# Layer-norm factors of a two-layer graph network split between GpSimd and VectorE, with later stages and unrolled panel loops

## The edit

The nine small GpSimd instructions of a layer norm's factors become one, the power; adding epsilon and the Newton step go to VectorE. GpSimd's low halves of pass 2, the constant term `t1` of pass 1, the affine step of pass 2 and the bias of pass 3 go to VectorE too. The edge weights use fewer instructions. In pass 1 the transpose of a panel's normalised rows is one slot later, and its relu and layer-2 products come a panel later; in pass 2 the stages are put behind other halves, and the last norm of a panel is carried into the next. All panel loops are unrolled in Python. The diff, cut to its core:

```diff
-def panel_loop(eng, steps, per_panel, body):
...
-    with eng.Fori(0, (PANELS - 2) // 2) as pair:
-        for k in range(2):
...
-            body(p, (1 + k) % 2)
...
+def each_panel(body):
+
+    for p in range(PANELS):
+        body(p, p % 2)
...
                 pe.wait_ge(S.u_copied, r + 1)
                 pe.wait_ge(S.xt_copied, r + 1)
-                if isinstance(r, int) and r == PANELS - 1:
+                if not (isinstance(r, int) and r == 0):
                     pe.wait_ge(S.v_done, r)
-                else:
-                    pe.wait_ge(S.slot_dve, r * SLOTS + (SLOTS + 2))
...
+                    if late and q == 1:
+                        stage_layer2(p - 2)
                     if post and q == 2:
                         stage_own(p - 1, 1 - par)
                     if post and q == 3:
                         stage_layer1(p - 1)
-                    if post and q == 6:
+                    if post and q == 7:
                         stage_hT(p - 1)
-                    if q == 7 and isinstance(p, int) and p == PANELS - 1:
-                        stage_sums(p)
-                    if post and q == 7:
-                        stage_layer2(p - 1)
-            panel_loop(pe, None, 0, panel)
+            each_panel(panel)
+            stage_sums(PANELS - 1)
...
+                    if late and q == 0:
+                        relus(p - 2)
...
-                    if post and q == 5:
+                    if post and q == 6:
                         normalise(p - 1)
-                    if post and q == 6:
-                        relus(p - 1)
...
-        def layer_norm_factors(pool, steps, out_sem):
...
-            steps.did(pool.tensor_tensor(v, mv[:, :, 1], lnc[:, 0, :], ALU.add))
-            steps.did(pool.tensor_tensor(nm, mv[:, :, 0], lnc[:, 3, :], ALU.mult))
...
-            steps.did(pool.tensor_tensor(y, v, lnc[:, 1, :], ALU.pow))
...
-            steps.did(pool.tensor_tensor(t, y, y, ALU.mult))
...
-            steps.did(pool.tensor_tensor(t, t, lnc[:, 2, :], ALU.add))
...
-            steps.did(pool.tensor_tensor(y, y, t, ALU.mult))
-            steps.settle()
-            pool.tensor_tensor(ln[:, 4, :], nm, y, ALU.mult).then_inc(out_sem, 1)
...
-        def pool_factors1(pool, S, steps, r):
-            pool.wait_ge(S.stats_ready, r + 1)
-            layer_norm_factors(pool, steps, S.factors)
...
+        def pool_root(pool, var_ready, root_ready, n):
+
+            pool.wait_ge(var_ready, n)
+            pool.tensor_tensor(ln[:, 3, :], ln[:, 0, :], minus_half[:, :], ALU.pow).then_inc(root_ready, 1)
...
+        def ln_stats(steps, dve, rows, var_ready):
...
-            last.then_inc(ready, 1)
+                steps.did(dve.bn_aggr(mv[:, b, :], bnst[:, b, :]))
+            steps.settle()
+            dve.tensor_scalar(ln[:, 0, :], mv[:, :, 1], LN_EPS, None, ALU.add).then_inc(var_ready, 1)
+
+        def ln_factors(steps, dve, root_ready, n, factors):
+
+            v, scale, t, y = ln[:, 0, :], ln[:, 1, :], ln[:, 2, :], ln[:, 3, :]
+            dve.wait_ge(root_ready, n)
+            steps.did(dve.scalar_tensor_tensor(t, y, -0.5, y, ALU.mult, ALU.mult))
+            steps.settle()
+            steps.did(dve.tensor_tensor(t, t, v, ALU.mult))
+            steps.settle()
+            steps.did(dve.scalar_tensor_tensor(scale, t, 1.5, y, ALU.add, ALU.mult))
+            steps.settle()
+            dve.scalar_tensor_tensor(ln[:, 4, :], mv[:, :, 0], -1.0, scale, ALU.mult, ALU.mult).then_inc(factors, 1)
...
+            def constants1(rp):
+                steps.settle()
                 for b in range(BLK):
...
-                dve.tensor_copy(blocks(s_all, r), w[:, 0, :]).then_inc(S.edge_ready, 1)
+                    steps.did(dve.scalar_tensor_tensor(t1[:, b, :], bw1B[:, :], st[:, rp, 2, b:b + 1], bs1B[:, :],
+                                                       ALU.mult, ALU.add))
+                steps.settle()
 
             def layer1(r, rp):
-                dve.wait_ge(S.t1_ready, r + 1)
                 for b in range(BLK):
                     dve.wait_ge(S.p12_done, r * BLK + (b + 1))
                     steps.did(dve.scalar_tensor_tensor(z[:, b, :], ps[:, T[b], 0:H], st[:, rp, 0, b:b + 1],
                                                        t1[:, b, :], ALU.mult, ALU.add))
                 steps.settle()
-                for b in range(BLK):
-                    steps.did(dve.tensor_tensor(z[:, b, :], z[:, b, :], ps[:, T[b], H:2 * H], ALU.add))
-                steps.settle()
-                ln_stats(steps, dve, lambda b: z[:, b, :], S.stats_ready)
+                steps.did(dve.tensor_tensor(z[:, :, :], z[:, :, :], ps[:, T[0]:T[0] + BLK, H:2 * H], ALU.add))
+                steps.settle()
+                ln_stats(steps, dve, lambda b: z[:, b, :], S.var_ready)
+
+            def factors1(r):
+                ln_factors(steps, dve, S.root_ready, r + 1, S.factors)
...
                     slot(p, q)
                     if not post and detect and q == 2:
@@ -802,15 +747,19 @@
                         dve_setup_products(dve)
                     if post and q == 1:
                         edge(p - 1, 1 - par)
+                    if late and q == 2:
+                        layer2(p - 2, par)
+                    if post and q == 3:
+                        constants1(1 - par)
                     if post and q == 4:
                         layer1(p - 1, 1 - par)
+                    if post and q == 5:
+                        factors1(p - 1)
                 if post:
                     dve.wait_ge(S.sums_out, p)
...
-                if post and not (isinstance(p, int) and p == PANELS - 1):
-                    layer2(p - 1, 1 - par)
...
-        def low_half(eng, p, h, done, halves):
+        def low_half(eng, p, h):
             eng.wait_ge(loaded[h // 2], (p + PANELS) * 16)
             split_waits(eng, p, h)
             eng.wait_ge(hi2, p * (2 * SLOTS) + (h + 1))
             eng.tensor_tensor(half_of(ml, h), ring[:, h // 2, (h % 2) * HALF:(h % 2 + 1) * HALF],
-                              half_of(mh, h).bitcast(FP32), ALU.subtract).then_inc(done, low_counts(h, halves))
+                              half_of(mh, h).bitcast(FP32), ALU.subtract).then_inc(lo2, 1)
...
-                    if not post and h == 4:
+                    if not post and h == 1:
+                        relus1(PANELS - 2)
+                    if not post and h == 3:
                         copies1(PANELS - 1, 1)
-                    if not post and h == 11:
+                    if not post and h == 9:
                         normalise1(PANELS - 1)
-                    if not post and h == 12:
+                    if not post and h == 10:
                         relus1(PANELS - 1)
+                    if late and h == 1:
+                        norm(p - 2, 1)
                     if post and h == 3:
                         copy_y(p - 1, 1 - par)
-                    if post and h == 8:
+                    if post and h == 11:
                         norm(p - 1, 0)
-                    if post and h == 15:
-                        norm(p - 1, 1)
-            panel_loop2(act, None, 0, panel)
...
-        def pool_affine2(pool, steps, r):
-
-            pool.wait_ge(normed2, r * 2 + 1)
-            steps.did(pool.tensor_tensor(z[:, :, D:2 * D], z[:, :, D:2 * D],
-                                         g2B[:, :].unsqueeze(1).to_broadcast([P, BLK, D]), ALU.mult))
...
-            pool.tensor_tensor(z[:, :, D:2 * D], z[:, :, D:2 * D],
-                               be2B[:, :].unsqueeze(1).to_broadcast([P, BLK, D]), ALU.add).then_inc(affine2, 1)
...
+        def pool_pass2(pool):
+            pool_root(pool, S1.var_ready, S1.root_ready, PANELS)
 
             def panel(p, par):
-                post = not (isinstance(p, int) and p == 0)
-                low_half(pool, p, POOL_HALVES[0], lo2_pool, POOL_HALVES)
-                if not post:
-                    pool_t1(pool, S1, steps1, PANELS - 1, 1)
-                else:
-                    pool_factors2(pool, steps, p - 1, 0)
-                low_half(pool, p, POOL_HALVES[1], lo2_pool, POOL_HALVES)
-                if not post:
-                    pool_factors1(pool, S1, steps1, PANELS - 1)
-                else:
-                    pool_affine2(pool, steps, p - 1)
-                    pool_factors2(pool, steps, p - 1, 1)
-            panel_loop2(pool, steps, PER_POOL2, panel)
-
+                if not (isinstance(p, int) and p == 0):
+                    pool_root2(pool, p - 1, 0)
+                    pool_root2(pool, p - 1, 1)
+            each_panel(panel)
             pool_x2(pool, 0)
+            pool_root2(pool, PANELS - 1, 0)
             pool_x2(pool, 1)
-            pool_factors2(pool, steps, PANELS - 1, 0)
-            pool_affine2(pool, steps, PANELS - 1)
-            pool_factors2(pool, steps, PANELS - 1, 1)
             pool_x2(pool, 2)
+            pool_root2(pool, PANELS - 1, 1)
             pool_x2(pool, 3)
 
...
```

(133 more changed lines are left out.)

158 lines of the change are left out of this document (38 added, 120 removed).

## The program it belongs to

```python
def gnn_layer(h, M, W_in, b_in, W_out, b_out, W_self, b_self, gamma, beta):
    A = M / (jnp.sum(M, axis=0, keepdims=True) + 1e-8)
    mask = A > 1e-6
    W = jnp.where(mask, A, 0.0)
    T = h @ W_in + b_in
    agg = jnp.where(jnp.any(mask, axis=0)[:, None],
                    jnp.einsum('ji,jd->id', W, T) / (jnp.sum(W, axis=0)[:, None] + 1e-8), T)
    out = agg @ W_out + b_out + (h @ W_self + b_self)
    mu, var = mean(out), mean(square(out - mu))             # over the features
    return (out - mu) * jax.lax.rsqrt(var + 1e-5) * gamma + beta

h = relu(gnn_layer(x, adj, ...))                            # 128 -> 256
h = relu(gnn_layer(h, adj, ...))                            # 256 -> 128
x1 = layernorm(x + h)
out1, out2 = mlp3(adj @ x1 * (2 + eps1)), mlp3(adj @ x2 * (2 + eps2))   # three relu layers of 128x128
return layernorm(x1 + concat(out1, out2) @ Wm.T + bm)
```

## The kernel as it stood

| | before |
|---|---|
| time, median of 3 | 1125.27 us (1124.54 to 1126.14) |
| span of the profiled execution | 1119.7 us (its own time was not kept apart from the three) |
| mean granted TensorE clock | 0.930 |
| PE busy | 963.1 us (86%) |
| VectorE (DVE) busy | 789.9 us (71%) |
| ScalarE (ACT) busy | 602.5 us (54%) |
| GpSimd (POOL) busy | 330.8 us (30%), 375 instructions |
| chain that ended last | PE 39%, issue 28%, POOL 21%, DVE 5%, ACT 3% |

### Its profile

One profiled execution on the slowest core, in us unless ns is written; L12 is line 12 of the kernel. 1 busy time (PEld: TensorE's weight loads), 2 busy tenths in 40 slices (PEclk: granted clock), 3 DMA queues, 4 the chain that ended last, 5 costly groups with the idle time before them and its releaser, 6 DMA issues.

```text
span 1119.7 us, 12433 instructions
## 1 busy us (share of the span) xinstructions
PE 963.1 (86%) x3580; PEld 672.9 (60%) x3580; DVE 789.9 (71%) x997; ACT 602.5 (54%) x662; POOL 330.8 (30%) x375
## 2 busy tenths in 40 slices
PE   4989797887979579777787776799999999999996
PEld 1545354454545367556565555677787878777774
DVE  1896685958759487667576678787777777786861
ACT  4869586585856445655556554443434344343433
POOL 3052323413233242566545666200000000011001
PEclk8999898988989789888898888899999999999998
DMA  9995564645650065777787778999979788987900
GB/s 268 372 359 185 160 203 146 234 144 176 204 170 0 12 221 189 254 252 239 252 285 245 253 166 166 203 214 211 217 148 195 163 173 177 178 170 150 206 1 19
DMA packets 235224, 212.18 MB, mean 190 GB/s; under 512 B 8033, under 2 KB 173537, under 8 KB 235185
## 3 DMA queue, kind: packets, MB, share of 16 engines
q1 hardware_dynamic: 224000, 205.55, 69.6%
q10 hardware_dynamic: 10640, 5.31, 1.8%
q0 software_dynamic: 544, 0.86, 0.4%
HBM read 207.49 MB, written 4.19 MB: 189 GB/s over the span
## 4 chain that ended last, share of the span: by engine, by line
PE 39%; issue 28%; POOL 21%; DVE 5%; ACT 3%; SPq 2%; DMA 1%; POOLq 1%; ACTq 0%; DVEq 0%
PE ps L1163 10%; PE ps L1164 10%; PE ps L1169 10%; PE ps L1193 4%; POOL ln L649 3%; POOL ln L646 3%; POOL ml L926 2%; POOL t L666 2%; POOL ln L659 2%; POOL ln L647 2%; PE ps L1200 1%; POOL t L669 1%; POOL ln L661 1%; SPq L424 1%; ACT z L939 1%
## 5 line engine op out<-in xcount | busy, mean ns | idle before, releaser
L562 PE MATMUL ps<-ring,xs 128*128 128x512 f32 x512 | 241.3, 625 | 15.0 <-DMA ring<-in_adj_dram 15.0
L1259 ACT ACTIVATE mh<-ring 128x2048 fp32r<-128x2048 f32 x64 | 122.5, 1914 | 199.7 <-PE ps L1169 198.9
L926 DVE TENSOR_TENSOR ml<-ring,mh 128x1024 fp32r<-128x1024 f32 x112 | 160.9, 1488 | 80.3 <-ACT mh L958 75.7
L1342 DVE TENSOR_TENSOR ml<-ring,mh 128x2048 fp32r<-128x2048 f32 x64 | 148.8, 2325 | 88.8 <-ACT mh L1259 88.8
L562 PEld LDWEIGHTS ps<-ring,xs 128*128 128x128 f32 x512 | 101.5, 203 | 129.9 <-issue 112.1
L958 ACT ACTIVATE mh<-ring 128x1024 fp32r<-128x1024 f32 x128 | 132.1, 1054 | 67.4 <-PE ps L1128 55.0
L1335 DVE STREAM_TRANSPOSE ring<-ring 128x2048 f32<-128x2048 f32 x64 | 147.7, 2307 | 10.9 <-DMA ring<-in_adj_dram 4.7
L620 ACT ACTIVATE junk_a<-ring,nbig 128x2048 int8<-128x2048 f32 x64 | 128.0, 2000 | 11.8 <-DMA ring<-in_adj_dram 7.2
L1123 PE MATMUL ps<-mh,vh 128*128 128x512 f32 x256 | 112.2, 438 | 21.0 <-ACT mh L958 21.0
L1128 PE MATMUL ps<-ml,vh 128*128 128x512 f32 x256 | 93.1, 448 | 40.5 <-POOL ml L926 29.8
L646 POOL TENSOR_TENSOR ln<-mv,lnc 128x4 f32<-128x4 f32 x32 | 35.4, 1107 | 306.1 <-DVE mv L696 306.1
(11 more groups left out here) (158 smaller groups left out, 1362.2 us busy)
## 6 DMA issues: line engine op xcount, KB each, us to landing
ring<-in_adj_dram SPq DMA_DIRECT2D x120, 1024.0 KB, 5.8
ring<-in_adj_dram SPq DMA_DIRECT2D x256, 256.0 KB, 5.2
xp<-in_x_dram SPq DMA_DIRECT2D x16, 256.0 KB, 8.8
xs<-in_x_dram SPq DMA_DIRECT2D x8, 256.0 KB, 10.3
x_rows<-z ACTq DMA_DIRECT2D x8, 256.0 KB, 6.6
self<-in_L_gnn_x_dram SPq DMA_DIRECT2D x16, 128.0 KB, 6.3
ring<-x_rows SPq DMA_DIRECT2D x8, 256.0 KB, 4.6
xp<-x_rows SPq DMA_DIRECT2D x8, 256.0 KB, 6.3
```

Of the source, the lines that this page charges most:

```text
L562: last = pe.matmul(ps[:, par, :], xs[:, k, :], ring[:, q, b * PANEL:(b + 1) * PANEL], start=(k == 0), stop=False, skip_group_check=True)
L926: eng.tensor_tensor(half_of(ml, h), ring[:, h // 2, (h % 2) * HALF:(h % 2 + 1) * HALF], half_of(mh, h).bitcast(FP32), ALU.subtract).then_i ...
L1259: act.activation(pieces(mh, q), turned_slot(q), ACT.Copy).then_inc(hi3, 1)
L1342: dve.tensor_tensor(pieces(ml, q), turned_slot(q), pieces(mh, q).bitcast(FP32), ALU.subtract).then_inc(lo3, 1)
```

## Expected

Passes 1 and 2 were taken as bound by the round trip through GpSimd inside each panel, pass 3 by TensorE. Savings of 42, 42 and about 4 us sum to 88: 1125 - 88 = 1037 us, between 1008 and 1066.

## On the chip

New time over old: 0.895, so faster.

The changed kernel takes 1006.85 us (median of 4, 1005.97 to 1009.13); the kernel before takes 1125.15 us (median of 4). The ratio is 0.895, 95% interval 0.8938 to 0.8963, or 118.3 us less. The predicted 1037 us was 30 us too high, and its range began just above the result.

What follows compares the result with a forecast made beforehand.

Steps and rivals of the forecast that it cites:

- TensorE at about 40 us sets the panel; I take 41.: Pass 1: with both waits removed, TensorE sets the panel at 41 us instead of about 47; seven panels save 42 us.
- VectorE gains about 3 us of work: Pass 1: VectorE, busy 34.1 us a panel before, gains about 3 us, leaving TensorE to set the panel.
- The transfers alone would want about 27 us. I take 29 us.: Pass 2: transfers and VectorE each about 27 us; panel falls from 35 to 29 us, saving 42 us over seven panels.
- 16 cost about 18.4 us: Pass 2: VectorE's 16 low halves a panel, at 1.15 us each with GpSimd quiet, 1.67 when one of GpSimd overlaps.
- The boundary between the passes and the tail give about 4 us more.: Between passes 1 and 2 and at the kernel's end: about 4 us saved beyond the panels' savings.
- The way to end slower: Low halves stay at 1.67 us, pass 2 needs about 36 us a panel, pass 1 gains nothing: 1132 us; slower has chance 0.03.
- 42 + 42 + 4 = 88 us: Whole kernel: savings of 42 us in pass 1, 42 in pass 2, about 4 at the boundary and tail.

## Review

### Why the forecast had the mechanism right and the size too small

**The outcome and its main cause.** The change took 118.3 us off 1125.15. In the profiled runs 62.4 us of it lie in pass 1 and 52.9 in pass 2, and most of both comes from taking work off GpSimd that stood in the round of every panel. With the factors put back on GpSimd, the kernel took 1060.0 us instead of 1006.9, nearly all of it in pass 2 (277.4 us instead of 230.5). With two low halves a panel put back alone it took 1033.8 (pass 2: 257.0). The two are not to be added, 46.9 and 26.5 us being more than the 52.9; and no run put back the affine step or the former places of pass 2, so their shares are open. In pass 1 the later places and the shorter factors stand in for each other: with the places undone alone the kernel took 1007.5 us, the same, and with the factors undone alone pass 1 ended 5.4 us later; with both undone it ended at 341.3 us instead of 314.5, and with the constant term on GpSimd too at 352.1, of the 376.9 before. That is 37.6 of the 62.4 us. The constant term's step is hardly its own length: at equal clock a panel with it on GpSimd takes 0.3 us more, and most of its 10.8 us is TensorE's lower clock. Over all of pass 1, too, part of the gain is the clock and not the waits themselves: TensorE's busy time in a panel fell from 39.9 to 37.7 us, 15 us over seven panels.

**The rest of pass 1.** From 352.1 to 376.9 us are 24.8 us, 3.5 a panel, for which no run was made. The timelines of the two kernels have one turn of each: from the layer-2 result to the variance VectorE takes 25.9 us before and 24.4 in the kernel with early places, factors and constant term on GpSimd, as its edge weights have fewer instructions and its gaps are smaller; GpSimd's factors take 9.2 us before and 6.8 there, where eight small instructions wait for a long addition twice and nine did so three times; from the transposes to the layer-2 result it takes 10.6 and 11.0. Together 3.5 us a panel, as the ends ask, but read from the traces and not tested. Unrolling alone moved the end of pass 1 by 1.0 us, and the time by 7.7 us, so the loops do not explain it.

**"TensorE at about 40 us sets the panel; I take 41."** Right that TensorE would set it, wrong in the size, and this is the larger part of the miss. The 39.9 us were read at a granted clock of 0.89 as if they were work. With the 7.1 us wait gone TensorE is granted 1.00, does the same work in 37.7 us, and the panel takes 38.1. That is 2.9 us less than taken, 2.2 by the clock and the rest slack that was not needed, 20 us over seven panels. That the clock by itself changes the busy time was shown inside one run, the one with the early places, the factors and the constant term on GpSimd: of two panels with the same wait of 3.65 us and the same instructions, one took 41.35 us with the clock at 1.00 and one 44.33 with it at 0.92. The Trainium skill, TensorE: Matmul & The Clock Gate, section "What's actually happening", says that the clock is 1.2 or 2.4 GHz by how busy TensorE has been of late; the traces agree, as the eight transposes took 1.97 us behind the wait of 7.1 us in the kernel before and 1.04 without a wait in the changed one. A wait of 1.28 us a panel left the clock at 1.00.

**"VectorE gains about 3 us of work", in pass 1.** It gained none, 34.9 us a panel before and 34.6 after. It took over the constant term (1.7 us) and the Newton step, but its edge weights got shorter, and its additions, stretched beside GpSimd's work to 2.53 us on average, take 2.29. The forecast did not rest on it, as TensorE sets the panel.

**"The transfers alone would want about 27 us. I take 29 us."** The size was nearly right, the limit was not. A panel of pass 2 takes 27.0 us, but no engine waits for a transfer in five panels of the changed kernel, and the transfer queue waits 114.4 of their 135 us for VectorE to free slots; the DMA share is 0.94. The chain of a panel is 21.0 us of TensorE's products and 5.9 us of VectorE, which puts a low half, the affine step, the residual and the next statistics in a row while TensorE stands 2.3 us. That this comes to the 27 us of the transfers is luck as far as the trace shows; no run tested it. VectorE is busy 25.8 of it, where 27 was forecast. The 2 us too many would be 14 us in seven panels; the pass gave 52.9 us instead of 42, 10.9 more, as its first and last panels gained less.

**"16 cost about 18.4 us", the low halves.** Right: 18.9 us measured, 1.18 each. The reason given, that they are short once GpSimd is quiet, is what the run with two low halves back on GpSimd shows: six of VectorE's took 9.20 us there, with one of GpSimd's beside them, where six alone take 7.0.

**"The boundary between the passes and the tail give about 4 us more."** They gave nothing: +1.3 us from the last product of pass 1 to the first low-part product of pass 2, and -0.7 us from the last low-part product of pass 2 to the end.

**The way to end slower.** It asked that low halves stay crowded at 1.67 us and that waits for GpSimd's power eat the gain of pass 1. Neither came: low halves take 1.18 us, and VectorE does wait for the power in pass 1, but 0.9 us a panel.

The sum in one line: 42 + 42 + 4 = 88 us forecast, 62.4 + 52.9 - 0.6 = 114.7 us in the spans.

### What to carry to other kernels

Where every engine idles somewhere in a panel, as in pass 1 before (TensorE 7.1 us, VectorE 10.8), look for the closed round and count what lies on it; a piece of work on a slow engine costs its whole length there, and moving it to a busier engine can win. Moving stages later and shortening the chain between them are substitutes: try the cheaper one first and expect no sum of the two. When a change removes a wait of TensorE, take its busy time from rows at full granted clock, not from the rows with the wait.

### What the runs showed of the hardware

- A GpSimd instruction on 128x4 elements took 0.20 us beside a VectorE instruction that reads one SBUF tensor, and 2.2 us beside an addition of 2.29 us that reads two. The power took 1.0 us alone, 1.95 beside low halves of 1.2 us, and 2.99 beside an addition of 2.29 us.
- The other way round, a VectorE instruction on 128x4 elements took 2.29 us behind GpSimd's low half of 2.33 us, 0.15 elsewhere.
- With a wait of 3.65 us ahead of a panel the granted clock was 1.00 in one panel, 0.95 in one and 0.92 in three of the same run. With waits of 3.33 us, with the early places and the factors on GpSimd, eight transposes behind the wait took 1.09 us three times and 1.97 us three times. With waits of 1.28 us they took 1.09 us all six times, and the clock stayed at 1.00.
